# One embedding, attention and expert tower: a new order of TensorE's work in a pipelined step

## The edit

It moves parts of every engine's `step`, gives `mixed_gates` of the first group another bank (mb[0]), its own semaphores and a later place (pass 2, behind the scores), and moves the turning of `W_up` and `mixed_gate_weights` from the first f pass's middle to its end. The turning, a plain float32 transpose before, becomes two float32r matmuls against a float32r identity (high and low part).

```diff
@@ -482,11 +485,14 @@
                 def silu_z_of(f, k):
                     act.wait_ge(s_up_mm, 2 * KI * f.n + KI + k + 1)
                     wait(act, s_hst, KI * (f.n - 1))
-                    last = act.activation(silu_z[:, f.p, k, :], fb[k % 2][:, 0:GT], ACT.Silu)
-                    if k == 2:
-                        wait(act, s_gm, 2 * f.n - 1)
-                        last = copy(g_parts[:], fb[0][0:R, GT:GT + 4 * NH * NT])
-                    last.then_inc(s_sz, 1)
+                    if k == 2 and f.n > 0:
+                        mixed_gates(f, fb[0])
+                    act.activation(silu_z[:, f.p, k, :], fb[k % 2][:, 0:GT], ACT.Silu).then_inc(s_sz, 1)
+
+                def mixed_gates(f, bank):
+                    act.wait_ge(s_gm_mm, f.n + 1)
+                    wait(act, s_gm, 2 * f.n - 1)
+                    copy(g_parts[:], bank[0:R, GT:GT + 4 * NH * NT]).then_inc(s_gp, 1)
                 def x_act_of(f, pair):
                     act.wait_ge(s_conv, CONV * f.n + CONV // 2 * (pair + 1))
@@ -587,12 +593,12 @@
                         c_t_of(a, 1)
                         c_t_of(a, 2)
                         c_t_of(a, 3)
-                    if f: xn_t_of(f)
-                    if a:
+                        if a.n == 0: mixed_gates(a, mb[0])
                         v_of(a, 0)
                         log_f(a)
                         v_of(a, 1)
-                        v_of(a, 2)
+                    if f: xn_t_of(f)
+                    if a: v_of(a, 2)
                     if m: xn2_t_of(m)
                     if a: v_of(a, 3)
                     if f:
@@ -664,6 +670,9 @@
                     dve.wait_ge(s_prep_mm, 2)
                     dve.tensor_copy(gx_w[:].rearrange("p h g -> p (h g)"), ab[1][:, 0:32]).then_inc(s_prep, 1)
                     dve.tensor_copy(gm_w[:].rearrange("p h g -> p (h g)"), ab[1][:, 32:64]).then_inc(s_prep, 1)
+                    dve.tensor_copy(ident_r[:], ident[:]).then_inc(s_prep, 1)
+
+                def turn_up():
                     for b in range(2):
                         dve.wait_ge(s_prep_mm, 3 + b)
                         dve.tensor_copy(up_t[:, 2 * b:2 * b + 2, :].rearrange("p k d -> p (k d)"),
@@ -673,7 +682,7 @@
                     dve.wait_ge(s_prep_mm, 5)
                     made = ab[1][:, 0:KD * 2 * NH].rearrange("p (c g) -> p c g", c=KD)
                     dve.tensor_copy(g_w[:, :, 0:2 * NH], made).then_inc(s_prep, 1)
-                    dve.wait_ge(s_prep, 14)
+                    dve.wait_ge(s_prep, 15)
                     dve.tensor_tensor(g_w[:, :, 2 * NH:], made, g_w[:, :, 0:2 * NH].bitcast(f32),
                                       ALU.subtract).then_inc(s_prep, 1)
...
@@ -946,15 +955,17 @@
                     if m: ln2_stats(m)
                     if f:
                         ln1_stats(f)
+                    if a:
+                        if a.n == 0: mixed_gates(a)
+                        gates_of(a)
+                    if f:
                         xn_of(f)
                         if f.n == 0: split_up()
-                    if a: gates_of(a)
                     if m: xn2_of(m)
+                    if a: log_f(a)
                     if f: xn_lo_of(f)
                     if f and f.n == 0: merge_weights()
-                    if a: log_f(a)
                     if m: xn2_lo_of(m)
-                    if f and f.n == 0: mixed_gate_weights()
                     if a: a_of(a)
                     if f: conv_of(f, 0, (1,))
                     if a: top_gates(a)
@@ -983,11 +994,11 @@
                         norm_2(a, 0)
                         head_stats(a, 0)
                         head_var(a, 0)
+                    if m: expert_act(m, 3)
+                    if a:
                         head_stats(a, 1)
                         head_var(a, 1)
                         norm_2(a, 1)
-                    if m: expert_act(m, 3)
-                    if a:
                         head_stats(a, 2)
                         head_var(a, 2)
                         last_channel(a, 0)
@@ -1004,10 +1015,12 @@
                     if m: base_of(m)
                     if final(e, f, a): sort.late_rows(dve)
                     if a: state(a)
-                    if f: mixed_gates(f)
+                    if f and f.n > 0: mixed_gates(f)
                     if e: embed(e)
                     if a: h2_of(a)
                     if f and f.n == 0:
+                        turn_up()
+                        mixed_gate_weights()
                         centre_values()
                         split_shared()
                         put_gate_columns()
@@ -1033,17 +1046,20 @@
                         last = pe.matmul(ab[1][:, 32 + 8 * h:40 + 8 * h], v_raw[:, h], g_raw[:, 2, h],
                                          start=True, stop=True)
                     last.then_inc(s_prep_mm, 1)
-                    pe.wait_ge(s_w_front, 3 * 16)
+
+                def turn_up():
+                    pe.wait_ge(s_prep, 12)
                     for k in range(KI):
                         for c in range(KD):
                             at = (k % 2) * D + c * 128
-                            last = pe.transpose(ab[2 + k // 2][:, at:at + 128],
-                                                up_raw[:, c, k * 128:(k + 1) * 128], ident[:])
+                            for up_w in (up_hi, up_lo):
+                                last = pe.matmul(ab[2 + k // 2][:, at:at + 128], up_w[:, c, k * 128:(k + 1) * 128],
+                                                 ident_r[:], start=(up_w is up_hi), stop=(up_w is up_lo))
                         if k % 2:
                             last.then_inc(s_prep_mm, 1)
                 def mixed_gate_weights():
-                    pe.wait_ge(s_prep, 13)
+                    pe.wait_ge(s_prep, 14)
                     for c in range(KD):
                         for k in range(KI):
                             last = pe.matmul(ab[1][:, 8 * c:8 * c + 8], up_t[:, k, c * 128:(c + 1) * 128], gm_w[:, k],
@@ -1130,16 +1146,20 @@
                 def mixed_gates(f):
                     if f.n == 0:
-                        pe.wait_ge(s_prep, 15)
-                    pe.wait_ge(s_sz, KI * f.n + 1)
+                        bank = mb[0]
+                        pe.wait_ge(s_prep, 16)
+                    else:
+                        bank = fb[0]
+                        pe.wait_ge(s_sz, KI * f.n + 1)
                     for j in range(NT):
                         tile = slice(j * R, (j + 1) * R)
-                        dst = fb[0][0:R, GT + 16 * j:GT + 16 * (j + 1)]
+                        dst = bank[0:R, GT + 16 * j:GT + 16 * (j + 1)]
                         for c in range(KD):
                             pe.matmul(dst, xn_hi[:, c, tile], g_w[:, c], start=(c == 0), stop=False)
                         for c in range(KD):
-                            pe.matmul(dst[:, 0:2 * NH], xn_lo[:, c, tile], g_w[:, c, 0:2 * NH],
-                                      start=False, stop=(c == KD - 1))
+                            last = pe.matmul(dst[:, 0:2 * NH], xn_lo[:, c, tile], g_w[:, c, 0:2 * NH],
+                                             start=False, stop=(c == KD - 1))
+                    last.then_inc(s_gm_mm, 1)
                 def scores(a, j):
...
@@ -1278,38 +1298,35 @@
                         scores(a, 1)
                         scores(a, 2)
                         scores(a, 3)
+                        if a.n == 0: mixed_gates(a)
+                        v_of(a, 0)
+                        v_of(a, 1)
                     if f: to_columns(fb, xn, s_xn, f.n, s_xnt_mm)
                     if f and f.n == 0: merge_weights()
-                    if a:
-                        v_of(a, 0)
-                        v_of(a, 1)
-                        v_of(a, 2)
+                    if a: v_of(a, 2)
                     if m: to_columns(mb, xn2, s_xn2, m.n, s_xn2t_mm)
                     if a: v_of(a, 3)
                     if f: up(f, 0)
                     if a: f_sums(a)
                     if f:
                         up(f, 1)
-                        if f.n == 0: mixed_gate_weights()
+                        up(f, 2)
                     if a: gates_t(a)
-                    if f: up(f, 2)
-                    if a: tops_t(a)
                     if f: up(f, 3)
+                    if m: route(m)
                     if a:
+                        tops_t(a)
                         decay(a, 0)
                         decay(a, 1)
-                    if m: route(m)
-                    if a:
                         decay(a, 2)
                         decay(a, 3)
                     if f: up(f, 4)
-                    if m:
-                        gate_up(m, 0)
-                        gate_up(m, 1)
+                    if m: gate_up(m, 0)
                     if a:
                         heads(a, 0)
                         heads(a, 1)
                     if m:
```

(21 more changed lines are left out.)

## The program it belongs to

```python
h = tok(x)                                 # 64 images, 36 patches of 768 values -> 256 columns, plus two class rows: (64, 38, 256)
y = layernorm(h)
xm, z = split(y @ W_up)                    # 512 columns each
x_act = silu(causal_conv(xm) + conv_b)     # 4 taps
q, k, v = headwise(x_act, Wq), headwise(x_act, Wk), headwise(xm, Wv)
gates = concat([q, k, v]) @ [W_ig, W_fg] + [b_ig, b_fg]          # per head
C = (q @ k.T) * scale * exp(cumulated log_sigmoid(fg) + ig - row maximum)      # causal
o = norm((C / max(|sum C|, exp(-max))) @ v)
h = h + ((o * norm_w + skip * x_act) * silu(z)) @ W_down
y = layernorm(h)
e = argmax(y @ gate_w)                     # one of 32 experts
h = h + shared_swiglu(y) + expert_swiglu[e](y * sigmoid(max logit))
```

## Baseline

| | |
|---|---|
| median of 3 runs | 771.79 us |
| the profiled execution: its own time, its span | 779.17 us, 777.4 us |
| mean granted TensorE clock in it | 0.907 |
| TensorE busy (matmul) | 677.9 us, 87% |
| VectorE busy | 467.3 us, 60% |
| ScalarE busy | 391.7 us, 50% |
| GpSimd busy | 228.2 us, 29% |
| xn's transposes (L1082), in the steady part | every 61.4 to 61.5 us (239.02, 300.46, 361.93, 423.43 us) |

### Profiler output for the unedited kernel

How to read it: one execution, slowest core, us unless ns; L and a number is a source line. 1 busy time by engine, 2 the same in 40 slices (tenths; PEclk the granted TensorE clock), 3 DMA queues, 4 the chain that set the end, 5 groups by cost and what they waited for, 6 DMA issues and landing times. The chain is left out here.

```text
span 777.4 us, 11728 instructions
## 1 busy us (share of the span) xinstructions
PE 677.9 (87%) x4005; PEld 575.1 (74%) x4005; DVE 467.3 (60%) x1528; ACT 391.7 (50%) x856; POOL 228.2 (29%) x249
## 2 busy tenths in 40 slices
PE   4978998998898898898898998876589999999993
PEld 3867877877877877787787886755468888888882
DVE  1353665864765675575577394474557767767671
ACT  1146728527517616725733844621256666666660
POOL 3000110133033043043043034043246665312451
PEclk9587698999999999999999899786979999999998
DMA  8129210020020020012001001014189999899870
GB/s 310 45 55 366 62 47 1 18 79 17 17 78 17 11 79 23 1 43 70 1 26 33 9 18 41 4 41 180 53 310 383 379 376 361 308 385 406 287 278 14
DMA packets 46260, 101.69 MB, mean 131 GB/s; under 512 B 10951, under 2 KB 32245, under 8 KB 41328
## 3 DMA queue, kind: packets, MB, share of 16 engines
q1 hardware_dynamic: 35184, 89.07, 31.8%
q0 software_dynamic: 9488, 8.52, 4.1%
q10 hardware_dynamic: 1520, 3.23, 1.3%
HBM read 80.17 MB, written 23.32 MB: 133 GB/s over the span
## 5 line engine op out<-in xcount | busy, mean ns | idle before, releaser
L404 POOL TENSOR_TENSOR rstd_h<-var_h,minus_half 76x4 f32<-76x4 f32 x32 | 32.4, 1012 | 248.2 <-DVE var_h L835 248.2
L1823 PE MATMUL bank<-w_hi,x_hi 128*128 128x512 f32 x148 | 57.7, 471 | 1.9 <-DVE x_lo L1733 1.9
L1651 POOL DMA_INDIRECT out<-rows,bg x32 | 37.5, 1172 | 70.4 <-DVE rows L1721 63.5
L1059 PE MATMUL bank<-patch,lin_w 128*128 128x288 f32 x192 | 51.3, 421 | 7.7 <-DMA col_t<-cols 7.7
L1059 PEld LDWEIGHTS bank<-patch,lin_w 128*128 128x128 f32 x192 | 37.2, 197 | 17.8 <-POOL v L381 7.7
L448 ACT ACTIVATE att_t<-bank 128x304 f32<-128x304 f32 x16 | 6.8, 424 | 85.5 <-PE bank L1206 84.8
L739 DVE SCALAR_TENSOR_TENSOR y<-xm,conv_t,y 128x296 f32<-128x296 f32 (+2 forms) x96 | 44.2, 512 | 6.5 <-ACT xm L448 6.5
L1823 PE MATMUL bank<-w_lo,x_hi 128*128 128x512 f32 x148 | 47.2, 401 | 0.0
L1823 PE MATMUL bank<-w_hi,x_lo 128*128 128x512 f32 x148 | 47.0, 399 | 0.0
L1265 PE MATMUL bank<-act_t,sd_w 128*128 128x304 f32 x128 | 37.9, 453 | 8.5 <-DVE act_t L934 8.5
L1727 DVE TENSOR_TENSOR w_lo<-wts,w_hi 128x1024 fp32r<-128x1024 f32 x36 | 43.1, 1217 | 0.3 <-ACT w_hi L1774 0.3
(11 more groups left out here) (248 smaller groups left out, 1801.3 us busy)
## 6 DMA issues: line engine op xcount, KB each, us to landing
wts<-w_exp SPq DMA_DIRECT2D x18, 1024.0 KB, 9.6
x_act<-w_exp SPq DMA_DIRECT2D x10, 1024.0 KB, 9.2
silu_z<-w_exp SPq DMA_DIRECT2D x9, 1024.0 KB, 9.3
wts_down<-w_exp SPq DMA_DIRECT2D x18, 512.0 KB, 7.7
patch<-patches SPq DMA_DIRECT2D x8, 864.0 KB, 6.3
down_w<-w_exp SPq DMA_DIRECT2D x10, 512.0 KB, 8.6
lin_w<-w_exp SPq DMA_DIRECT2D x9, 512.0 KB, 8.2
b_zone_dram<-act_t SPq DMA_DIRECT2D x1, 4160.0 KB, 28.1
```

Of the source, the lines that this page charges most:

```text
L1059: last = pe.matmul(fb[c][:, 0:GS * N], lin_w[:, k, c * 128:(c + 1) * 128], patch[:, k, :], start=(k == 0), stop=(k == KF - 1))
L1651: pool.indirect_dma_start(out, bass.IndirectOffsetOnAxis(ap=rows_at, axis=0), rows[:, k % 4, :], None, bounds_check=T - 1, oob_is_err=Fals ...
L1823: last = pe.matmul(banks[2 + 2 * e + u][:, :], x[:, e, c * SLOT:(c + 1) * SLOT], w[:, e, u, c * I:(c + 1) * I], start=(n == 0), stop=(n == ...
```

## On the chip

New time over old: 0.9648, so faster.

The changed kernel has a median of 745.5 us over 4 runs (743.38 to 747.62) beside 772.29 us for the kernel before in the same measurement. The ratio is 0.9648, 95% interval 0.96 to 0.9697, which is 27.2 us of 772.29. The forecast was 746 us, range 735 to 761.

A forecast was written before the change was run, and what follows sets the result against it. TensorE was taken to bound the groups phase. Four full steps at 4.7 us and three others at about 2.5 us gave 19 + 7 = 26 us; 771.8 - 26 gives about 746 us, range 735 to 761.

The forecast's parts named there:

- the 4.7 that were forecast: Gain per full step, in four steps: 1.5 us from xn, 1 and 1.7 us of clock, 0.5 us of gate_up's wait.
- the three other steps: Groups-phase steps with both f and a besides the four full ones, expected to gain about 2.5 us each.
- the price of the low clock: TensorE behind the gate_up wait: granted clock averages 0.58 for 4 us, wasting 1.7 us more.
- The terms for xn: TensorE's wait for xn in a step: two v tiles cover it, about 1.5 us, plus 1 us of clock behind it.
- The strongest way to the other side: log_f's table loads ahead of xn's copies on ScalarE delay up(0), the clock drops, about 778 us; chance of slower 0.04.
- The 1.7 us of clock behind gate_up, and 0.5 us of its wait: Heads 0 and 1 fill gate_up's 2.08 us wait; ranks must then wait, so only 0.5 us of it is gained.
- The first pass: Prologue: turned weights go into q_of's 5.60 us wait for VectorE; early savings mostly returned, 0 to 3 us gained.

## Afterwards

### Why the prediction was right, and where its reasons were not

The forecast of 746 us (measured 745.5) was right in sum. The steps of the pipeline set the end of the groups phase, and they became shorter: a full step took 61.5 us in the profile of before (an execution of 779.17 us), 59.2 to 61.4 us in a profile of 768.59 us with the same steady order and only the first pass changed, and 55.5 to 55.8 us after. The experts phase did not change (213.45 us before, 213.99 after). Against the profile of 768.59 us, which is near the median of before, the four later full steps gained 4.2 to 5.7 us each, on average the 4.7 that were forecast, and the three other steps together 5.8 us where 7.5 were forecast. But the terms behind the 4.7 us were right only in part, and that they came out at this sum is partly luck: a gain was left out, another was counted as a risk, and the price of the low clock was taken for a fixed one.

**The main cause.** The part of the change around xn makes most of the gain: v tiles 0 and 1 on TensorE, and log_f with its table loads on ScalarE, both ahead of xn. With that whole part undone (v tiles, log_f and gates_of put back on their engines) the kernel took 763.13 us, 0.9925 of before, where the changed kernel takes 0.9648, so 2.8 of the 3.5 per cent hang on it. With log_f alone put back the kernel took 758.24 us (0.984), with the v tiles alone put back 761.77 us (0.988).

What the moves shorten is the idle time of ScalarE, an engine that is busy for only half of the whole time. The decay exponentials stand at the end of a chain: xn, its copies on ScalarE, up, xm's copies on ScalarE, the decay. From the start of xm's copies to the table load of the decay ScalarE took 5.6 us in the steps of all kernels that were compared. Ahead of xm's copies it has the same work in all of them, and is idle in between. In the step of before it was idle for 2.55 us ahead of xn's copies and 1.28 us behind them, then did log_f's two table loads (1.28 us each) and two small activations from 366.10 to 369.13 us, and xm's copies started 16.25 us into the step. In the changed kernel the v tiles give ScalarE work in the first of these gaps, log_f fills the rest, the idle times are 0.43 and 0.31 us, and xm's copies start 13.15 us into the step. At the full clock they started at 15.35 us with the whole part undone and at 14.12 us with the v tiles ahead but log_f behind.

**The terms for xn (1.5 us of TensorE's wait and 1 us of clock in each step).** The size was near: the first part of a step, up to the decay's table load, became 3.14 us shorter than in the profile of before. It divides so. The v tiles ahead are worth 1.2 us at the full clock (20.96 to 19.72 us), near the forecast of 1.5. log_f ahead as well is worth 1.0 us more (19.72 to 18.73 us) and was not in the sum. The low clock behind the wait for xn cost 0.9 us in the profile of before (21.87 against 20.96 us), as forecast, but it is no price of that order: two steps of the kernel with the old order around xn had the same wait of 1.52 us and kept the full clock. What failed is that the term was put down to TensorE's idle time and the clock behind it. Filling the two waits of the kernel before with matmuls that nothing uses took idle time away and made the kernel 0.8% slower (ratio 1.0082, 1.0053 to 1.0112), with the low clock now elsewhere in the step.

**"The strongest way to the other side": log_f ahead of xn's copies delays up(0).** It does so, by 0.7 us: up(0) started 11.9 us into the step, and 11.2 us with log_f alone put back. But the placing was weighed with the wrong sign. Put ahead, together with the v tiles, log_f is worth 1.0 us of a step, since xm's copies, not up(0), are what the rest of the step hangs on. With the v tiles behind xn it is worth nothing in a step (58.10 to 58.39 us with log_f ahead, 58.15 us with it behind, where the clock fell at nearly the same places).

**The 1.7 us of clock behind gate_up, and 0.5 us of its wait, by the heads' new place.** The second part of a step fell by 2.71 us against the profile of before and by 1.1 to 2.7 us against the profile of 768.59 us with the same steady order; forecast were 2.2. But this isn't a fixed price of the heads' old place. With the heads alone put back the kernel took 747.5 us (0.9707, 0.9649 to 0.9765), 0.6% more than the changed kernel by the ratios and within the scatter. One of its full steps paid 4 us (a wait of 2.82 us and half-clock matmuls behind it), the four others nothing. The forecast was right that `ranks` and VectorE would take back most of the filled wait: new waits of 0.74 and 0.61 us show in a step.

**What the sum left out.** In the second part a wait of 0.85 us in each step went away, that of `shared_down` for act_t (8.5 us over 8 times before, 1.3 us over 2 after). It is there in every kernel in which VectorE computes the last expert activation, `expert_act(3)`, behind the statistics of the second head tile, and gone where it is ahead. No run moved it alone. All the steady moves besides those around xn are together worth 0.9% (770.75 us, 1.0016, with all steady moves put back, 763.13 us, 0.9925, with only those around xn put back).

**The first pass (the turned and merged weights made at its end), 0 to 3 us.** Alone it gave nothing that can be measured: 770.75 us, 1.0016 (0.9978 to 1.0054). The turned weights are made on the same serial path of VectorE that the first q_of waits for, as the prediction had it, and that wait stayed (5.52 us, before 5.60).

**Still open.** Why the clock falls where it does is not shown. It fell behind waits of 1.5 to 2.8 us, but also in dense work with no wait of over 0.5 us ahead in its step, and a kernel with 6.3 us of idle time in a step kept it at 1.00. How much of the gain is less low clock was not separated: the order around xn explains about 14 us at the full clock (2.3 us in six steps) of the 21 us that it is worth by the ratios. The new places of `gates_of`, `expert_act(3)`, `route`, `tops_t` and `gates_t` were never tried alone.

On ScalarE's loads, the Trainium skill, ScalarE: Activation LUTs, section "What ACT_TABLE_LOAD costs", gives about 1283 ns for a load and a drain of about 1380 ns with it. The trace agrees on the load (1.28 us) and shows no such gap here: the load starts at 366.10 us, 0.02 us behind the copy ahead of it, ends at 367.38 us, and the exponential starts at 367.39 us.

### What to carry to other kernels

A wait of the busiest engine is worth filling only if the work that fills it is taken out of a later place on the path, and one should ask of every engine in the chain behind the wait what it could do in the same gap; here ScalarE's table loads were nearly half of the answer (1.0 of 2.2 us in a step), and ScalarE, though busy for only half of the time, set the length of this part. Matmuls that only keep the engine busy brought nothing. Divide a step at a fixed instruction and compare the parts at the same granted clock before putting a difference down to the clock.

log_f still loads two tables in each step, for exp and then for ln. The Trainium skill, ScalarE: Activation LUTs, section "Table sets: the hidden batching unit", lists a set that holds both, with which one of the two loads (1.28 us here) could go; no run here tried it.

### What the runs showed of the hardware

The granted clock fell to its lower level (0.50, 1.2 GHz) for 3 to 14 us at a time in the full steps, at places that differed from step to step of one kernel, though the instructions were the same. What it cost depended on the place: with the heads put back, four steps that held a low stretch took 55.55 to 55.90 us and the fifth 59.93 us. In the changed kernel it was down for 3.4 us between 185 and 191 us, while ScalarE computed the decay (1.99 of 2.00 us busy, fourth column of busy times), and that step took 55.80 us against 55.54 to 55.65 us at the full clock:

```profile
185.00:187.00 2.00, 2.00 (x12) 2.00 (x12) 0.48 (x2) 1.99 (x10) 0.00 (x0) 0.75 0.00 0
187.00:189.00 2.00, 2.00 (x10) 1.99 (x9) 0.46 (x1) 1.98 (x11) 0.00 (x0) 0.50 0.00 0
189.00:191.00 2.00, 2.00 (x18) 2.00 (x17) 0.39 (x1) 1.57 (x2) 0.00 (x0) 0.90 0.00 0
```
